# A norm's scale and shift folded into the query, key and value weights, and semaphores cleared without a meeting of their own

**Profiler page.** The page is one execution under the profiler, slowest core; times in us unless marked ns, Lnnn a source line. Parts: engine busy times, 40 slices in busy tenths (PEclk is TensorE's granted clock), DMA queues, the critical chain, the costliest instruction groups (busy, mean ns, idle before and its releaser), DMA issues.

```text
span 390.7 us, 9222 instructions; the slowest of 8 cores (389.0 to 390.7 us)
## 1 busy us (share of the span) xinstructions
PE 374.0 (96%) x3312; PEld 327.3 (84%) x3312; DVE 303.7 (78%) x723; ACT 252.5 (65%) x518; POOL 85.8 (22%) x95
## 2 busy tenths in 40 slices
PE   7789899999999999999999999999999999999992
PEld 7669688888998888989879888997899988889991
DVE  4979899997558696658879968988776886447795
ACT  3899899997778588985789778955233143122322
POOL 2100062077710032037200430011670100000020
PEclk9999999999999999999999999999999999999998
DMA  7879876930000883023366720113300000000011
GB/s 203 216 167 184 233 168 167 223 66 2 3 2 1 178 187 70 2 66 125 66 153 180 171 109 0 40 47 86 132 0 2 1 2 0 2 2 0 3 54 56
DMA packets 16333, 32.88 MB, mean 84 GB/s; under 512 B 2848, under 2 KB 3360, under 8 KB 15776
## 3 DMA queue, kind: packets, MB, share of 16 engines
q1 hardware_dynamic: 16288, 32.28, 33.2%
HBM read 14.44 MB, written 1.05 MB: 40 GB/s over the span
## 4 chain that ended last, share of the span: by engine, by line
PE 77%; SPq 8%; DMA 5%; DVE 4%; issue 3%; ACT 3%; DVEq 0%; ACTq 0%
PE all_turn_bank L939 12%; PE all_dense L316 9%; PE all_dense L318 8%; PE all_dense L317 8%; SPq L757 7%; PE all_score_bank L932 6%; PE all_mix_bank L953 6%; PE all_bank L316 5%; PE all_bank L317 5%; PE all_bank L318 5%; PE all_bank L1203 4%; PE all_bank L1202 3%; DMA shared_adj_arrived<-adj 2%; DMA all_stack<-all_hidden 2%; PE all_dense L910 1%
## 5 line engine op out<-in xcount | busy, mean ns | idle before, releaser
L1272 ACT ACTIVATE all_prob<-all_prob,all_low 128x512 f32<-128x512 f32 x128 | 91.5, 717 | 8.0 <-DVE all_low L1521 7.3
L939 PE MATMUL all_turn_bank<-shared_ident,all_prob 128*128 128x128 f32 x512 | 73.1, 274 | 0.6 <-ACT all_probT L1278 0.4
L939 PEld LDWEIGHTS all_turn_bank<-shared_ident,all_prob 128*128 128x128 f32 x512 | 59.5, 140 | 11.2 <-issue 3.6
L932 PE MATMUL all_score_bank<-all_stack 128*128 128x512 f32 x128 | 51.3, 446 | 2.2 <-DMA all_stack<-shared_parts 1.2
L1521 DVE CUSTOM_DVE_ANT_0 all_prob<-all_score_bank,shared_bias_arrived 128x512 f32<-128x512 f32 x64 | 42.6, 685 | 6.7 <-PE all_turn_bank L939 5.1
L1278 ACT ACTIVATE all_probT<-all_turn_bank 128x512 f32<-128x512 f32 x73 | 42.0, 591 | 8.6 <-PE all_turn_bank L939 8.4
L1521 DVE CUSTOM_DVE_ANT_0 all_prob<-all_score_bank,shared_no_edge 128x512 f32<-128x512 f32 x64 | 42.7, 684 | 2.2 <-PE all_score_bank L932 1.9
L1529 DVE COPY all_probT<-all_turn_bank 128x512 f32<-128x512 f32 x55 | 37.2, 684 | 3.9 <-PE all_turn_bank L939 3.8
L953 PE MATMUL all_mix_bank<-all_probT,all_value 128*32 128x128 f32 x1024 | 33.2, 275 | 0.0
L953 PEld LDWEIGHTS all_mix_bank<-all_probT,all_value 128*32 128x32 f32 x1024 | 26.4, 109 | 5.5 <-issue 5.1
L932 PEld LDWEIGHTS all_score_bank<-all_stack 128*128 128x128 f32 x128 | 21.8, 189 | 6.7 <-DMA all_stack<-shared_parts 2.1
(11 more groups left out here) (386 smaller groups left out, 1076.6 us busy)
## 6 DMA issues: line engine op xcount, KB each, us to landing
all_stack<-shared_parts SPq DMA_DIRECT2D x64, 128.0 KB, 2.4
all_stack<-shared_adj SPq DMA_DIRECT2D x48, 128.0 KB, 3.8
all_stack<-all_hidden SPq DMA_DIRECT2D x16, 128.0 KB, 6.1
shared_xres<-x SPq DMA_DIRECT2D x4, 256.0 KB, 5.9
shared_adj_arrived<-adj SPq DMA_DIRECT2D x2, 512.0 KB, 9.0
shared_gelu<-adj SPq DMA_DIRECT2D x2, 512.0 KB, 9.3
shared_w1l_arrived<-L_gnn_w SPq DMA_DIRECT2D x1, 1024.0 KB, 8.5
shared_w2l_arrived<-L_gnn_w SPq DMA_DIRECT2D x1, 1024.0 KB, 10.8
```

The costliest lines, as they stand in the source:

```text
L932: pe.matmul(score_bank[:, n % SCORES], stack[b][:, 0, h, q * P:(q + 1) * P], stack[b][:, 1, h], start=True, stop=True).then_inc(scores, 1)
L939: mm = pe.transpose(turn_bank[:, n % 2, b * P:(b + 1) * P], prob[:, n % PROBS, b * P:(b + 1) * P], ident[:])
L1272: act.activation(prob[:, n % PROBS], prob[:, n % PROBS], ACT.Exp, bias=low[s][:, column(i, g):column(i, g) + 1], scale=-1.0, accum_out=tot ...
```

**Old kernel.**

| | before |
|---|---|
| median of three runs | 393.33 us (393.04 to 395.49) |
| time of the profiled execution | 392.6 us |
| its span, slowest of 8 cores | 390.7 us (cores from 389.0) |
| TensorE matmuls | 374.0 us busy, 96% of the span |
| VectorE | 303.7 us, 78% |
| ScalarE | 252.5 us, 65% |
| GpSimd | 85.8 us, 22% |
| TensorE busy from 0 to 10, 10 to 20, 20 to 30 us | 8.04, 8.02, 8.66 us |
| ScalarE busy in the same stretches | 3.67, 8.36, 9.04 us |
| VectorE busy in the same stretches | 5.09, 9.14, 8.14 us |

**Reference program.**

```python
def _L0_gnn_ref(x, adj_matrix, edge_attr_matrix, ln1_g, ln1_b, ..., wq, bq, wk, bk, wv, bv, wo, bo, w1, b1, w2, b2):
    nx = _ln(x, ln1_g, ln1_b)            # (x - mean) * rsqrt(var + 1e-5) * ln1_g + ln1_b
    q = (nx @ wq + bq).reshape(b, s, H, HD).transpose(0, 2, 1, 3)
    k = (nx @ wk + bk).reshape(b, s, H, HD).transpose(0, 2, 1, 3)
    v = (nx @ wv + bv).reshape(b, s, H, HD).transpose(0, 2, 1, 3)
    scores = jnp.einsum('bhqd,bhkd->bhqk', q, k) / np.sqrt(HD) + bias
    attn = jax.nn.softmax(scores, axis=-1)
    out = jnp.einsum('bhqk,bhkd->bhqd', attn, v)
    x1 = residual + (out @ wo + bo)
    n2 = _ln(x1, ln2_g, ln2_b)
    mlp = jax.nn.gelu(n2 @ w1 + b1, approximate=False) @ w2 + b2
    return x1 + mlp
x = _L0_gnn_ref(...)   # x: 16 x 512 x 256, adj: 16 x 512 x 512, 8 heads of 32
x = _L1_gnn_ref(...)   # attention with 8 heads, then a norm
x = _L2_gnn_ref(...)   # attention with one head, then a norm
x = _L3_gnn_ref(...)   # label averages, a gated update, then a norm
```

**Modification.** The `linea` steps of layer 0 are gone. ScalarE scales the arriving query, key and value weights by the gain while it rounds them to their high parts, in two halves. VectorE makes the low parts in two halves. TensorE multiplies the shift by the unscaled weights (`shift`), and VectorE adds the result to the three biases (`foldbias`). `qk` waits for each feature half by itself, and its first step for the query weight alone. The lists of steps are new for all engines; the load of the columns goes ahead of that of the query weight, and the first group of warming products has 11 products and no longer 14. At the end, GpSimd clears most semaphores while the last rows are still being normed, and SyncE clears the rest after the last store has landed, with no meeting around the clears but the one at the end of the block.

```diff
-WARM = (14, 0, 3, 5, 8, 5, 8, 5, 1)
+WARM = (11, 0, 3, 5, 8, 5, 8, 5, 1)
...
         "pe": """
-            warm.0@0 turna.0@0 turna.1@0 warm.2@0 warm.3@0 qk.0@0 qk.1@0 v.0@0 v.1@0 qk.2@0 qk.3@0 score.0@0 turna.0@1
+            warm.0@0 turna.0@0 turna.1@0 shift.0@0 shift.1@0 warm.2@0 shift.2@0 qk.0@0 qk.1@0 v.0@0 v.1@0 qk.2@0 qk.3@0
...
         "act": """
-            whi.0@0 linea.0@0 fhia.0@0 whi.1@0 fhia.1@0 whi.2@0 steep.0@0 square.0@0 qhi.0@0 qhi.1@0 steep.1@0
+            whi.0@0 fhia.0@0 whi.1@0 fhia.1@0 whi.2@0 qhi.0@0 steep.0@0 qhi.1@0 square.0@0 steep.1@0 square.1@0 val.0@0
...
         "dve": """
-            stats1.0@0 stats1.1@0 norm1.0@0 norm1.1@0 wlo.0@0 linea.1@0 floa.0@0 wlo.1@0 floa.1@0 wlo.2@0 stats1.0@1
+            stats1.0@0 stats1.1@0 norm1.0@0 norm1.1@0 wlo.0@0 floa.0@0 floa.1@0 foldbias.0@0 wlo.1@0 wlo.2@0
+            foldbias.1@0 foldbias.2@0 qlo.0@0 stats1.0@1 qlo.1@0 stats1.1@1 norm1.0@1 edge.0@0 edge.1@0 edge.2@0
...
         "sp": """
-            loadx.0@0 loadx.1@0 firstw.0@0 columns.0@0 firstw.1@0 firstw.2@0 loadadj.0@0 loadx.0@1 loadx.1@1 loadadj.1@0
+            loadx.0@0 loadx.1@0 columns.0@0 firstw.0@0 firstw.1@0 firstw.2@0 loadadj.0@0 loadx.0@1 loadx.1@1 loadadj.1@0
...
-    def clear(self):
-        nums = [h.num for h in self.all]
-        self.nc.all_engine_barrier(sems_to_clear=range(min(nums), max(nums) + 1))
+    def numbers(self, first, last=None):
+
+        nums = [h.num for h in self.all[first:last]]
+        assert max(nums) - min(nums) + 1 == len(nums)
+        return range(min(nums), max(nums) + 1)
...
-                    pe.wait_ge(first_lo, {"qk": 2, "v": 3, "project": 4}[k])
+                    pe.wait_ge(first_lo, {"qk": 2 if i else 1, "v": 3, "project": 4}[k])
...
+                sp.wait_ge(cleared, 1)
+                sp.sem_clear(ph.numbers(0, until_end))
+
             @block.gpsimd
...
+                pool.wait_ge(end_last_stats, 2)
+                pool.sem_clear(ph.numbers(until_end)).then_inc(cleared, 1)
...
+                    elif k == "shift":
+
+                        key = weight_names[i]
+                        pe.wait_ge(first_loaded[key], 16)
+                        pe.wait_ge(columns_loaded, 16)
+                        for m in range(CT):
+                            for c in range(CT):
+                                mm = pe.matmul(score_bank[:, i, m:m + 1], arrived[key][:, c, m * P:(m + 1) * P],
+                                               ln1_b[:, c:c + 1], start=c == 0, stop=c == CT - 1)
+                        mm.then_inc(shifted, 1)
...
                     elif k == "qk":
-                        feats_hi.wait(pe, g, CT)
-                        feats_lo.wait(pe, g, CT)
                         wait_weights(pe, k, i, g)
                         bank = claim(pe, k, i, g)
                         for c in range(CT):
+                            feats_hi.wait(pe, g, c + 1)
+                            feats_lo.wait(pe, g, c + 1)
...
-                        act.activation(split[key][0], arrived[key], ACT.Copy).then_inc(first_hi, 1)
+                        if key == "wo":
+                            act.activation(split[key][0], arrived[key], ACT.Copy).then_inc(first_hi, 1)
+                            continue
+                        act.wait_ge(columns_loaded, 16)
+                        for c in range(CT):
+                            act.activation(split[key][0][:, c], arrived[key][:, c], ACT.Copy, scale=ln1_g[:, c:c + 1])\
+                                .then_inc(first_hi, 1)
...
-                        bank = bank_of("turnb" if first else "turna", i, g)
-                        act.activation(bank, bank, ACT.Identity, scale=gain[:, i:i + 1], bias=shift[:, i:i + 1])\
+                        bank = bank_of("turnb", i, g)
+                        act.activation(bank, bank, ACT.Identity, scale=ln2_g[:, i:i + 1], bias=ln2_b[:, i:i + 1])\
                             .then_inc(lined_act.of(g), 1)
                     elif k == "fhia":
-                        if g < GRAPHS:
-                            (lined_act, lined_dve)[i].wait(act, g, 1)
-                        else:
-                            turned_x.wait(act, g, i + 1)
+                        turned_x.wait(act, g, i + 1)
...
+                        dve.wait_ge(shifted, i + 1)
+                        for c in range(CT):
+                            done = dve.scalar_tensor_tensor(out=split[key][1][:, c], in0=arrived[key][:, c], scalar=ln1_g[:, c:c + 1],
+                                                            in1=split[key][0][:, c].bitcast(F32), op0=ALU.mult, op1=ALU.subtract)
+                        done.then_inc(first_lo, 1)
+                    elif k == "foldbias":
+
+                        dve.wait_ge(columns_loaded, 16)
+                        dve.wait_ge(shifted, i + 1)
+                        b = shared.column["L0_gnn_b" + "qkv"[i]]
+                        dve.tensor_tensor(b, b, score_bank[:, i, 0:CT], ALU.add).then_inc(bias_folded, 1)
...
-        ph.clear()
```

More of the change, by code:

```diff
@@ L112 @@
[L112 to L116, removed]
@@ new lines @@
+            score.0@0 score.1@0 score.2@0 turna.0@1 score.3@0 score.4@0 turn.0@0 turna.1@1 turn.1@0 score.5@0 warm.4@0
+            turn.2@0 score.6@0 turn.3@0 score.7@0 score.8@0 turn.4@0 v.0@1 turn.5@0 score.9@0 score.10@0 turn.6@0 v.1@1
+            turn.7@0 score.11@0 score.12@0 score.13@0 turn.8@0 turn.9@0 qk.0@1 score.14@0 score.15@0 turn.10@0 turn.11@0
+            mix.0@0 qk.1@1 turn.12@0 turn.13@0 score.16@0 mix.1@0 score.17@0 turn.14@0 turn.15@0 score.18@0 qk.2@1
+            turn.16@0 score.19@0 score.20@0 score.21@0 turn.17@0 turn.18@0 score.22@0 mix.2@0 turn.19@0 score.23@0
@@ new lines @@
+            score.24@0 score.25@0 turn.20@0 turn.21@0 score.26@0 mix.3@0 turn.22@0 turn.23@0 score.27@0 score.28@0
+            turn.24@0 score.29@0 mix.4@0 score.30@0 turn.25@0 turn.26@0 qk.3@1 turn.27@0 score.31@0 score.0@1 turn.28@0
+            score.1@1 turn.29@0 mix.5@0 score.2@1 turn.30@0 mix.6@0 score.3@1 turn.31@0 turn.0@1 score.4@1 spread.0@0
+            score.5@1 mix.7@0 score.6@1 spread.1@0 turn.1@1 score.7@1 turn.2@1 score.8@1 turn.3@1 turn.4@1 score.9@1
+            project.0@0 turn.5@1 turn.6@1 project.1@0 turn.7@1 score.10@1 score.11@1 turn.8@1 turn.9@1 score.12@1
@@ new lines @@
+            score.13@1 mix.0@1 mix.1@1 turn.10@1 turn.11@1 score.14@1 turnb.0@0 turnb.1@0 score.15@1 score.16@1 mix.2@1
+            turn.12@1 score.17@1 turn.13@1 score.18@1 up.0@0 turn.14@1 score.19@1 up.1@0 up.2@0 turn.15@1 up.3@0
+            score.20@1 turn.16@1 score.21@1 mix.3@1 up.4@0 turn.17@1 score.22@1 down.0@0 turn.18@1 score.23@1 down.1@0
+            turn.19@1 up.5@0 up.6@0 turn.20@1 score.24@1 up.7@0 score.25@1 mix.4@1 turn.21@1 score.26@1 turn.22@1
+            score.27@1 down.2@0 turn.23@1 down.3@0 score.28@1 turn.24@1 turn.25@1 turna.0@2 score.29@1 turna.1@2
@@ new lines @@
+            score.30@1 turn.26@1 turn.27@1 score.31@1 qk.0@2 qk.1@2 turn.28@1 turn.29@1 mix.5@1 turn.30@1 spread.0@1
+            turn.31@1 spread.1@1 mix.6@1 mix.7@1 qk.2@2 qk.3@2 score.0@2 score.1@2 project.0@1 turn.0@2 score.2@2
+            turn.1@2 project.1@1 v.0@2 score.3@2 score.4@2 score.5@2 v.1@2 turn.2@2 score.6@2 score.7@2 turn.3@2
+            score.8@2 turnb.0@1 turn.4@2 turnb.1@1 score.9@2 score.10@2 turn.5@2 mix.0@2 turn.6@2 score.11@2 up.0@1
+            score.12@2 up.1@1 turn.7@2 score.13@2 up.2@1 up.3@1 up.4@1 turn.8@2 mix.1@2 turn.9@2 score.14@2 score.15@2
@@ new lines @@
+            down.0@1 turn.10@2 turn.11@2 down.1@1 score.16@2 turn.12@2 turn.13@2 score.17@2 up.5@1 turn.14@2 up.6@1
+            up.7@1 turn.15@2 score.18@2 score.19@2 mix.2@2 mix.3@2 turn.16@2 down.2@1 score.20@2 score.21@2 turn.17@2
+            down.3@1 turn.18@2 score.22@2 turn.19@2 score.23@2 score.24@2 turn.20@2 turna.0@3 turna.1@3 score.25@2
+            turn.21@2 score.26@2 turn.22@2 qk.0@3 qk.1@3 turn.23@2 score.27@2 score.28@2 turn.24@2 mix.4@2 mix.5@2
+            turn.25@2 score.29@2 turn.26@2 score.30@2 score.31@2 turn.27@2 fold.0@2 turn.28@2 turn.29@2 score.0@3
@@ new lines @@
+            mix.6@2 turn.30@2 qk.2@3 turn.31@2 score.1@3 spread.0@2 score.2@3 mix.7@2 spread.1@2 turn.0@3 fold.1@2
+            qk.3@3 score.3@3 score.4@3 score.5@3 turn.1@3 turn.2@3 project.0@2 score.6@3 score.7@3 score.8@3 turn.3@3
+            project.1@2 turn.4@3 score.9@3 turn.5@3 score.10@3 turn.6@3 v.0@3 score.11@3 turn.7@3 turn.8@3 v.1@3
+            score.12@3 turn.9@3 score.13@3 score.14@3 turn.10@3 mix.0@3 mix.1@3 score.15@3 score.16@3 turn.11@3
+            turnx.0@2 turnx.1@2 score.17@3 mix.2@3 turn.12@3 query.0@2 turn.13@3 turn.14@3 query.1@2 value.0@2
@@ new lines @@
+            score.18@3 score.19@3 turn.15@3 turn.16@3 score2.0@2 score.20@3 turn.17@3 score2.1@2 turn2.0@2 score.21@3
+            turn.18@3 turn.19@3 score.22@3 value.1@2 score.23@3 turn.20@3 score.24@3 score2.2@2 score.25@3 turn.21@3
```

(44 more changed lines are left out.)

277 lines of the change are left out of this document (124 added, 153 removed).

**Effect.** The edit cost 1.7% of the run time.

The changed kernel takes 400.59 us, the median of six executions (398.61 to 401.68), and the kernel before takes 394.27 us beside it. The ratio is 1.017, with a 95% interval of 1.0141 to 1.020, so it is about 6.7 us slower by the ratio (the two medians lie 6.3 us apart). The profiled execution has 398.61 us with a span of 396.8 us; the spans of the eight cores run from 392.0 to 396.8 us, where those of before run from 389.0 to 390.7 us.

The account below looks back on a forecast made before the run. Away from its ends the kernel was taken as bound by TensorE, 96% busy. Savings of 1.0 + 0.3 + 0.6 = 1.9 us from 393.33 us gave 391.4 us, with a range of 389.3 to 393.6 us.

Parts of the forecast that it names:

- the strongest way to the other side: Start and later: first stacks wait for SyncE's queue and loads, new order costs a microsecond or two in waits; 394.5 us.
- The start term: Start up to the first score: projection about 1.5 us sooner, against some 0.5 us of VectorE work; about 1.0 us saved.
- VectorE's removed pass: Start: the gain and shift pass over the turned features goes, so the first projection, at 11.62 us, starts about 1.5 us sooner.
- the eviction: Start: the first query eviction goes ahead of two activations on the adjacency, opening the way for an earlier projection.
- the additions on VectorE: Start: three additions of folded biases, with the split of scaled weights in halves, cost some 0.5 us on VectorE.
- The term for the second graph: Second graph: ScalarE and VectorE lose one pass each, about 0.8 us, counted as 0.3 us since all engines are full.
- The end term: After the last store's issue: of 3.3 us to the span's end, the second meeting of all engines counts as 0.6 us saved.

**Why the prediction was wrong.**

**What was forecast.** The prediction had 391.4 us, 1.9 us less than before, from three terms: 1.0 us at the start, 0.3 us for the second graph, 0.6 us at the end. The ratio measured is 1.017, about 6.7 us more than before. It is useful to read the span in stretches: the start up to the first score product, four attention passes (two graphs in the first layer, two in the next), a last stretch up to TensorE's last product, and the end.

**The main cause: the new order of the steps.** With the old lists of steps put back behind the new start, and all else of the change kept, the loss fell from 1.7% to 0.58% of the time, so the order is worth 4.4 of the 6.7 us (2.9 to 5.9 us, an estimate from the two intervals). The order includes which engine does a step, since the lists also move copying steps between ScalarE and VectorE. In the traces the four passes and the last stretch are together 4.8 us longer in the changed kernel, and each is within 0.5 us of the old one with the old lists. The prediction named waits from the new order as part of the strongest way to the other side, with "a microsecond or two" and a time of 394.5 us, and put them at nothing in the sum. That is the step that failed: it treated the middle of the kernel as untouched, since no work is added there, though the diff exchanges every list in a kernel whose TensorE is 96% busy.

**One moved step is 1.8 us of it.** A GpSimd addition over 128x1024 that lasts 2.36 us was put behind the reciprocal roots that VectorE waits for. Both engines then start together, and VectorE's four tiles take 3.42 us in place of 1.38 us while TensorE waits. The last stretch is 125.3 us, where it was 123.2 us. With this one step back in its place the four tiles take 1.38 us, and the stretch is 123.5 us on all eight cores. The Trainium skill, SBUF — State Buffer, "Who interferes with whom", says that VectorE and GpSimd share one pair of ports, which goes to whoever comes first for a whole instruction, and that `tensor_scalar` is among the operations that can ask for it. The trace agrees: GpSimd started 60 ns earlier, VectorE's first instruction lasted 2.45 us in place of 0.41 us and ended just behind GpSimd's, and the three behind it kept their 0.40 us.

**Of the rest, some is only argued.** In the third pass TensorE waits 1.8 us for stack transfers that the old order had landed in time; the moved step behind it wasn't isolated. With GpSimd's whole list back and the other four lists new, the first three passes stayed long (46.4, 61.9 and 73.5 us, where they were 44.9, 61.2 and 71.6 us before), so their 3.7 us need the other engines' lists. Which steps of those it is stays open.

**The second cause: TensorE's clock, which the prediction didn't count at all.** The shift products and the fewer warming products have no price in its sum. The change puts products of one column between 8 and 14 us, and the granted clock falls from 2.4 to 1.2 GHz on six of eight cores for 3.4 or 6.8 us. Making eight warming products of the old kernel one column wide, and nothing else, lets the clock fall on all eight cores and costs 0.41% of the time (1.6 us). Making the shift products of the changed kernel 128 columns wide keeps the clock on all cores up to the first score, which then comes 2.4 us sooner in the mean. In the old order wide shift products are worth 3.2 us; in the new order it is 1.3 us, with intervals that overlap. Narrow products aren't the only way to lose it: with the old lists the clock fell before any shift product on two cores with narrow ones and on one with wide ones, after TensorE had waited 0.85 to 1.47 us for VectorE's normed rows. The changed start has three warming products fewer ahead of that wait, and whether they would have closed it was not tried. The Trainium skill, TensorE: Matmul & The Clock Gate, "What's actually happening", says that the gate follows how busy TensorE has been recently. The falls after a wait of TensorE fit that; the share of busy time in the profile doesn't tell the others, since TensorE stood at 95% busy from 8 to 10 us, ahead of the fall at 11.0 us.

**The start term, 1.0 us, was too large even at full clock.** The prediction expected the first projection 1.5 us sooner, from VectorE's removed pass. On a core that kept its clock it starts at 11.33 us, 0.3 us sooner than before, because 3.4 us of shift and warming products stand ahead of it on TensorE, all of it on the chain of waits. The first score came 0.5 us sooner there, and 0.6 us sooner in the mean of the eight cores that all kept their clock with wide shift products (21.7 us, where it was 22.3 us). What it did get right is the eviction: put ahead of the two activations on the adjacency, the first query eviction starts at 13.00 us, where it started at 13.82 us. The prediction priced the additions on VectorE and nothing on TensorE, where they stand in front.

**The term for the second graph, 0.3 us, can't be found.** With the old lists and the fold, the first pass, in whose course the second graph's features are made, is 45.4 us, where it was 44.9 us. The second is 60.9 us, where it was 61.2 us. Together they are 0.1 us longer.

**The end term had the right mechanism and was under-sized.** Clearing the semaphores with no meeting of their own saves 1.4 us, not 0.6 us: from VectorE's last instruction to the span's end it takes, in the mean of the cores, 3.8 us in both kernels with the old clearing and 2.4 us in all six with the new one, whatever their lists.

**The fold itself neither costs nor gains anything that these runs can show.** With the old order, wide shift products and the new clearing the kernel takes 0.23% less than before (interval 0.06 to 0.4%), about 0.9 us. The shorter end alone is worth 1.4 us, so nothing of the gain is left for the fold.

**What to carry to other kernels.**

A diff that also exchanges the order of steps is two changes, and the second needs its own price. Compare stretch by stretch between marks that both kernels have, on all cores, and look for stretches that grow where no work was added. Before moving a step of GpSimd, look at what VectorE does at that time: a GpSimd addition of 2.36 us, started just ahead of a short VectorE chain, cost that chain 2.04 us. Where small products stand among TensorE's first ones, try them wide: here sixteen passes of 128 columns took 1.95 us where one column took 1.84 us, and the clock stayed up on all eight cores where it had fallen on six.

**What the runs showed of the hardware.**

A TensorE that is shown as busy can lose its clock. In the changed kernel it was 1.90 of 2.00 us busy from 8 to 10 us and the granted clock then fell to half; with the same number of passes at 128 columns it did not, on any core, before the first score. Nor does it take narrow products: on one core of the kernel with the old lists it fell at 8.80 us, after waits of TensorE of 1.47 and 0.68 us and ahead of the first narrow product at 10.24 us. How long it stays low differs from core to core: 3.4, 6.8, 10.2 and 13.7 us were seen in one execution of one kernel, and the spans of that execution follow it: 388.8 to 389.8 us on the three cores with 3.4 us, 390.2 and 390.6 us with 6.8 us, 393.3 and 393.5 us with 10.2 us, and 394.5 us with 13.7 us. This is the kernel with the old lists behind the new start.

An fp32 pass of one column costs nearly what one of 128 columns costs: at the full clock 16 passes, each with its own weight load, took 1.84 us with one column and 1.95 us with 128 columns of the same identity.

ScalarE's first table load also moved. On core 5 it stands at 0.72 us in the kernel before and starts at 6.33 us in the changed one, when the columns have landed, in front of a first activation that now has two waits, for the weight and for the columns (that the second wait moves it is inferred, not tried):

```profile
6.33 1.28 ACT L1302 ACT_TABLE_LOAD   x1 [6.33 <-DMA shared_columns<-columns]
...
7.63 0.91 ACT L1302 ACTIVATE all_wqkh<-all_wqkl_arrived,shared_columns 128x256 fp32r<-128x256 f32 x2
```

The first weight activation starts at 7.63 us there, and at 6.86 us on the same core before. The chain of waits ran over the loads of the rows, VectorE's norm and TensorE's products at that time, so this cost nothing that these traces show.
